# Fewer plain float32 units in a Perceiver layer, and two attention stages one step later

## The diff under test

One unit of each weight block is whole instead of two, so 20 are whole and 60 split. Accordingly the buffers for split weights grow from 10 to 12 and those for turned whole units shrink from 8 to 4; the four buffers for turned split units (`TURN_SLOTS`) stay. ScalarE issues the exponentials of a group two steps behind its scores instead of one, but for the last group. VectorE's part of the attention output (the plain copy and the low part) comes one step behind ScalarE's high part, under the new stage `OUT_LOW`, unless the output projection begins first.

```diff
--- before.py
+++ after.py
@@ -15,14 +15,14 @@
 TB = 4
 RAW_SLOTS = 6
 EARLY_SLOTS = 3
-WT_SLOTS = 10
+WT_SLOTS = 12
 TP_BANKS = 3
-WHOLE_SLOTS, TURN_SLOTS = 8, 4
+WHOLE_SLOTS, TURN_SLOTS = 4, 4
 TURN_LEAD, HIGH_LEAD, LOW_LEAD = 14, 10, 9
 REFILL = 12
 PREPARED = 16
 ATT_SLOTS = 5
-WHOLE_MOST, WHOLE_LEAST, FIRST_Q, LAST_DENSE = 2, 2, 4, 4
+WHOLE_MOST = 1
 LEAD = 3
 EPS = 1e-5
 MASKED = -1e30
@@ -64,8 +64,7 @@
         kind, i = BLOCKS[b]
         if kind == "ctx":
             return 0
-        most = i < FIRST_Q if kind == "q" else i >= NQ - LAST_DENSE if kind == "dense" else True
-        return WHOLE_MOST if most else WHOLE_LEAST
+        return WHOLE_MOST
 
     whole = [u % TB < whole_units(u // TB) for u in range(NU)]
     is_ctx = [u < NC for u in range(NU)]
@@ -106,8 +105,8 @@
         pT = sb("pT", [P, G * P])
         o_sb = sb("o_sb", [P, G * P])
         aT_full = sb("aT_full", [P, ATT_SLOTS, WHOLE_MOST, P])
-        aT_hi = sb("aT_hi", [P, ATT_SLOTS, TB - WHOLE_LEAST, P], F32R)
-        aT_lo = sb("aT_lo", [P, ATT_SLOTS, TB - WHOLE_LEAST, P], F32R)
+        aT_hi = sb("aT_hi", [P, ATT_SLOTS, TB - WHOLE_MOST, P], F32R)
+        aT_lo = sb("aT_lo", [P, ATT_SLOTS, TB - WHOLE_MOST, P], F32R)
         ident = sb("ident", [P, P])
         ident_b = sb("ident_b", [P, P], BF16)
         mask = sb("mask", [P, G, P], BF16)
@@ -265,17 +264,18 @@
 
         PROJ = [k for k in BLOCKS if k[0] in "kvq"]
         QK = [k for k in PROJ if k[0] != "v"]
-        COPY, XPOSE, SCORE, EXP, PROBS, VALUES, OUT = range(7)
+        COPY, XPOSE, SCORE, EXP, PROBS, VALUES, OUT, OUT_LOW = range(8)
         when = {}
         for k in PROJ:
             when[k, COPY], when[k, XPOSE] = last_unit[k] + 1, last_unit[k] + (2 if k == ("q", NQ - 1) else 3)
             if k[0] == "q":
                 start = last_unit["dense", k[1]] - TB + 1
                 when[k, SCORE] = when[k, XPOSE] + 2
-                when[k, EXP] = when[k, SCORE] + 1
+                when[k, EXP] = when[k, SCORE] + (1 if k == ("q", NQ - 1) else 2)
                 when[k, PROBS] = min(when[k, SCORE] + 5, start - 5)
                 when[k, VALUES] = min(when[k, PROBS] + 2, start - 3)
                 when[k, OUT] = min(when[k, VALUES] + 3, start - 1)
+                when[k, OUT_LOW] = min(when[k, OUT] + 1, start - 1)
         STEPS = range(NC, NU)
         AFTER_NORM = [0, NCTX]
 
@@ -871,7 +871,7 @@
                                             att_out[:].rearrange("p (q c a) -> p q c a", q=G, c=TB),
                                             s_inv[:, i, :].unsqueeze(2).unsqueeze(3).to_broadcast([P, G, TB, 32]),
                                             ALU.mult).then_inc(o_ready, 1)
-                for kind, i in due(step, OUT):
+                for kind, i in due(step, OUT_LOW):
                     a = i % ATT_SLOTS
                     dve.wait_ge(aT_hi_ready, i + 1)
                     w = whole_units(BLOCKS.index(("dense", i)))
```

## The program it belongs to

```python
def layer(x, ctx, w_qkv, w_dense, W_gate, W_up, W_down):      # x 128x512, ctx 2048x512
    # cross attention, keys and values are the context itself
    x = x + softmax(layernorm(x) @ ctx.T) @ ctx
    # causal attention with grouped heads, float32
    qkv = layernorm(x) @ w_qkv.T
    q, k, v = split(qkv, [4096, 5120])                         # 32, 8, 8 heads of 128
    s = where(causal, q @ k.T / sqrt(128), min)                # 4 query heads for each key head
    x = x + (softmax(s) @ v) @ w_dense.T
    # gated feed-forward, float16 weights
    h = silu(layernorm(x) @ W_gate.T) * (layernorm(x) @ W_up.T)
    return x + h @ W_down.T
```

## Baseline

| | |
|---|---|
| median of 3 runs | 168.41 us (166.71 to 169.19) |
| the profiled execution | 166.6 us, its span 164.6 us |
| TensorE busy | 150.9 us (92% of the span) |
| VectorE, ScalarE, GpSimd busy | 101.7, 84.9, 54.2 us |
| subtractions on GpSimd, L355 | x40, 1277 ns each, 50.3 us |
| high parts on ScalarE, L636 | x40, 630 ns each, 24.7 us |
| exponentials on ScalarE, L707 | x32, idle before them 19.7 us, for the negated maxima of L862 |
| VectorE's copy of the attention output, L878 | x8, idle before it 11.6 us, for ScalarE's high part of L720 |

### Its profile

One profiled execution on the slowest core, in us unless ns is written; L12 is line 12 of the kernel. 1 busy time (PEld: TensorE's weight loads), 2 busy tenths in 40 slices (PEclk: granted clock), 3 DMA queues, 4 the chain that ended last, 5 costly groups with the idle time before them and its releaser, 6 DMA issues.

```text
span 164.6 us, 2292 instructions
## 1 busy us (share of the span) xinstructions
PE 150.9 (92%) x764; PEld 105.9 (64%) x764; DVE 101.7 (62%) x195; ACT 84.9 (52%) x202; POOL 54.2 (33%) x54
## 2 busy tenths in 40 slices
PE   0879999999599999999999999999999983999993
PEld 0768887446355758776676767667676762345993
DVE  1757669995686595688787858877743135113332
ACT  3354558824026584683928558282837100996320
POOL 5100000569306443383563918265354101000000
PEclk9999999999999999999999999999999999699999
DMA  4999999999999999999999999999999100000001
GB/s 141 284 393 339 223 222 225 222 225 222 225 222 224 225 232 235 237 240 242 241 243 230 233 230 231 228 237 258 279 228 290 44 0 0 0 0 4 0 0 64
DMA packets 67979, 31.34 MB, mean 190 GB/s; under 512 B 23040, under 2 KB 66304, under 8 KB 67968
## 3 DMA queue, kind: packets, MB, share of 16 engines
q1 hardware_dynamic: 67968, 31.20, 92.2%
HBM read 25.43 MB, written 0.26 MB: 156 GB/s over the span
## 4 chain that ended last, share of the span: by engine, by line
PE 80%; issue 7%; DMA 5%; DVE 2%; ACT 2%; POOL 2%; SPq 1%; POOLq 0%; ACTq 0%
PE bank L437 18%; PE bank L583 8%; PE bank L389 7%; PE bank L484 6%; PE bank L453 6%; PE bank L455 6%; PE bank L454 6%; DMA raw<-in_ctx 5%; PE bank L527 4%; PE bank L382 3%; PE bank L544 3%; PE bank L493 2%; PE bank L606 2%; PE bank L604 2%; POOL wt_lo L355 2%
## 5 line engine op out<-in xcount | busy, mean ns | idle before, releaser
L355 POOL TENSOR_TENSOR wt_lo<-turned_split,wt_hi 128x512 fp32r<-128x512 f32 x40 | 50.3, 1277 | 69.0 <-ACT wt_hi L636 68.9
L636 ACT ACTIVATE wt_hi<-turned_split 128x512 fp32r<-128x512 f32 x40 | 24.7, 630 | 0.7 <-DVE turned_split L766 0.7
L766 DVE STREAM_TRANSPOSE turned_whole<-raw 128x512 f32<-128x512 f32 x34 | 22.6, 681 | 1.9 <-PE bank L437 1.8
L437 PE MATMUL bank<-turned_whole,xT_full 128*128 128x512 f32 x48 | 23.0, 594 | 0.3 <-ACT xT_full L673 0.3
L766 DVE STREAM_TRANSPOSE turned_split<-raw 128x512 f32<-128x512 f32 x34 | 22.5, 682 | 0.0
L707 ACT ACTIVATE p_sb<-bank,s_negmax 128x128 f32<-128x128 f32 x32 | 11.3, 365 | 19.7 <-DVE s_negmax L862 19.7
L382 PE MATMUL bank<-ident,raw 128*128 128x128 f32 x64 | 11.1, 311 | 5.4 <-DMA raw<-in_ctx 5.4
L628 ACT ACTIVATE wt_hi<-bank 128x512 fp32r<-128x512 f32 x16 | 9.6, 598 | 12.2 <-PE bank L382 12.2
L453 PE MATMUL bank<-wt_hi,xT_hi 128*128 128x512 f32 x34 | 15.7, 462 | 0.0
L773 DVE TENSOR_TENSOR wt_lo<-bank,wt_hi 128x512 fp32r<-128x512 f32 x16 | 11.0, 690 | 5.4 <-ACT wt_hi L628 5.3
L583 PE MATMUL bank<-ffn_wt,raw 128*128 128x512 f16 (+1 forms) x64 | 14.0, 378 | 0.2 <-ACT raw L642 0.2
(11 more groups left out here) (121 smaller groups left out, 274.4 us busy)
## 6 DMA issues: line engine op xcount, KB each, us to landing
raw<-in_L_attn_w_qkv SPq DMA_DIRECT2D x36, 256.0 KB, 7.1
raw<-in_L_attn_w_dense SPq DMA_DIRECT2D x32, 256.0 KB, 6.3
raw<-in_ctx SPq DMA_DIRECT2D x3, 1024.0 KB, 9.7
ffn_wt<-in_L_attn_w_qkv SPq DMA_DIRECT2D x12, 256.0 KB, 7.1
raw<-in_ctx SPq DMA_DIRECT2D x4, 256.0 KB, 4.9
x_sb<-in_x SPq DMA_DIRECT2D x1, 256.0 KB, 2.9
out<-raw SPq DMA_DIRECT2D x2, 128.0 KB, 1.8
ffn_wt<-in_L_ffn_W_gate SPq DMA_TRANSPOSE x1, 11.8
```

The lines of the kernel that those rows point to most:

```text
L355: nc.gpsimd.tensor_tensor(wt_lo[:, n_split[u] % WT_SLOTS, :], turned(u), wt_hi[:, n_split[u] % WT_SLOTS, :].bitcast(F32), ALU.subtract).th ...
L437: nc.tensor.matmul(dst[:], full, turned(u), start=first, stop=False).then_inc(unit_used, 1)
L636: nc.scalar.activation(wt_hi[:, n_split[u] % WT_SLOTS, :], turned(u), ACT.Copy).then_inc(turned_hi_ready, 1)
L766: nc.vector.transpose(turned(u).rearrange("p (j b) -> p j b", b=32), part).then_inc(unit_turned, 1)
```

## Forecast, written ahead of the run

The prediction took TensorE to bound the kernel where the change acts. It summed 168.4 - 2.6 (converted units) + 0.3 (preparation) to about 166.1 us and predicted 166.2 us, range 163.8 to 170.2 us.

## Timing with the edit

Run time went up by 2.0%.

The changed kernel takes 170.76 us (median of 4 runs, 170.07 to 173.19), the kernel before 167.64 us (median of 4, 166.71 to 169.19): a ratio of 1.0195, 95% interval 1.0131 to 1.0259. It is slower, and outside the predicted range of 163.8 to 170.2 us. Its mean granted TensorE clock was 0.96, where the others had 0.98 to 0.989, so a part of its length is a slow execution and not the change.

The account below looks back on a forecast made before the run.

Parts of the forecast that it names:

- The change saves TensorE 0.08 to 0.16 us in each of 20 converted units, about 2.6 us.: Attention stretch: each plain float32 unit made split saves TensorE 0.08 us alone, 0.16 behind another split unit; about 2.6 us.
- GpSimd's 7.6 us and ScalarE's added copies still fit into TensorE's 9.3 us.: Two blocks: GpSimd's six subtractions, some 7.6 us, and ScalarE's 20 more copies of 0.63 us fit beside TensorE's 9.3 us.
- idle total of 32.1 us: GpSimd's idle time behind ScalarE's copies before the change, taken as a sign that the added work fits.
- The later exponentials let one copy pass ahead.: Attention stage: later exponentials let one ScalarE copy go ahead of the wait for the negated maxima; no size given.
- The preparation costs 0.3 us.: Preparation: twelve subtractions instead of eight, VectorE's last turn ends near 41.4 us, second normalisation pushed back by 0.3 us.
- The way to the other side: Attention groups: engines in fixed order wait for each other; eight 0.8 us stalls cost 6.4 us, about 172.5 us; chance 0.16.

## Review

### Why the prediction was wrong

**The main cause.** The change gives GpSimd six subtractions in each period of eight units instead of four, and with that closes a ring of three engines, GpSimd, VectorE and ScalarE, that is longer than TensorE's work. Two links close it in the changed kernel, and each was shown by removing it alone. One is the wait for one of four turning buffers: VectorE turns the next weights only when GpSimd has used up earlier ones, and its score maxima stand behind that turn. With six buffers the changed kernel took 163.93 us instead of 170.76. The other is that VectorE's negation of the maxima, 0.17 us by itself, was held until GpSimd's running subtraction ended, 0.99 us in all. Made from PSUM instead of SBUF it took 0.16 us every time and the kernel 164.66 us. The ring took 10.03 us in the changed kernel, where the period was 9.52 us before the change and 9.24 and 9.2 us with one link opened. With the two attention stages put back the negation is not held (0.17 us), and the wait for a buffer closes a ring of 10.07 us without it.

**"The change saves TensorE 0.08 to 0.16 us in each of 20 converted units, about 2.6 us."** Right in price. Where nothing held TensorE the period fell from 9.52 to 9.24 us, 0.14 us for each of its two converted units, which over 20 units is 2.8 us. Both kernels with one link opened were faster than the kernel before, by 1.3% and 1.5% (ratios 0.9873 and 0.9854).

**"GpSimd's 7.6 us and ScalarE's added copies still fit into TensorE's 9.3 us."** This is the step that failed. The sizes were right: GpSimd's six took 7.5 us, and no engine but TensorE was busy for more than 8.2 of 10 us. But a sum of busy time tells whether an engine can keep up only when it never has to stand, and GpSimd stood for 2.54 us in each period, waiting for ScalarE's next high part, which lay behind exponentials, which lay behind the maxima, which lay behind GpSimd. 7.49 + 2.54 = 10.03 us. To see it, the 2.5 us from the negated maxima to the next start of GpSimd should have been added to its run, not compared with an idle total of 32.1 us. That total was slack only as long as it was not on the way back.

**"The later exponentials let one copy pass ahead."** With four buffers this was worth 0.04 us in a period: the changed units with the stages put back took 171.04 us at a period of 10.07 us, and the moved stages without the changed units 166.88 us, against 167.06 for the kernel before. The forecast gave them no term in the sum, but took them as help. They help only once buffers are no longer what closes the ring: with six buffers the period was 9.67 us with the old stages, where the maxima came just behind GpSimd's fifth subtraction and the negation was held for the whole sixth (1.23 to 1.26 us), and 9.21 us with the new ones.

**"The preparation costs 0.3 us."** Undersized. VectorE's last turn there ended at 41.9 us (41.4 was forecast), but the second normalisation piece was also held beside a subtraction (two pieces took 1.27 us instead of 0.61), and the first weight product started 1.43 us later. In the profiled execution TensorE's clock then stood at 0.52 of full speed from 46 to 52 us, and the first block took 5.29 us instead of 3.18. That the longer stand did this is not shown: with only the two stages moved TensorE stood for the same 1.67 us as before the change, and its clock was 0.76 from 46 to 52 us in the profiled execution. With 12 instead of 16 units prepared, the start was back at 45.57 us with a full clock, and the kernel still took 169.96 us, while the kernel with the negation made from PSUM began its weights as late as the changed one, at 46.85 us, and took 164.66. So the start is not the main cause: the ring took the lead back.

**The way to the other side** was named: VectorE cannot turn until GpSimd frees one of four buffers, so the maxima, the exponentials and the copies come late, with a stall of 0.8 us in each of eight groups and 172.5 us. That is the ring but for the held negation. Its loss against a kernel that has one link opened is 10.03 - 9.24 = 0.79 us in a period, but it binds in five of them, 4 us. The 0.8 us had not been worked out from any row, so that it agrees is luck. This way got a chance of 0.16, on the strength of the busy sums. Added up without the hold, the ring from GpSimd's start back to itself is 9.21 us: two subtractions 2.50, VectorE to the maxima 3.99, negation 0.20 with its start, exponentials 1.42 with theirs, attention output 0.37, high part 0.65, start of GpSimd 0.08. That is no less than TensorE's 9.2 us, so there was no slack in it, and any hold counts in full. Three of the eight negations already took 0.47, 0.77 and 0.78 us in the kernel before, where the other five took 0.17; that was the sign to look for.

**What stays open.** The kernel with the PSUM negation is 6.1 us faster than the changed one (5.6 us if each is set against the kernel before as it was timed beside it), of which the middle accounts for 4.0 us. In the profiled executions the rest goes with TensorE's clock behind the normalisations, which differs between executions of like kernels; why it fell in one and not in the other, and how much of the 2 us between the medians it is, was not settled.

### What to carry to other kernels

When work moves to an engine that seems half idle, ask what that engine waits for, and follow the chain until it comes back to the same engine: if its length per period, work plus all the links that run one after the other, is above the bottleneck's period, the busy shares say nothing. Count the buffers that one engine frees for another together with every operation that stands behind that wait in program order, here four buffers and the score maxima. And look in such a chain for a tiny operation whose longest duration is far above its median.

### What the runs showed of the hardware

A VectorE operation on SBUF can be held by GpSimd without a wait in the profile: it shows as duration. The 128x4 negation took 0.17 us when GpSimd was idle, 0.99 us in the middle of the changed kernel and up to 1.31 us with six buffers, ending within 0.06 us of the end of a subtraction wherever the two were compared; with its input in PSUM it took 0.16 us in all eight cases. A TENSOR_TENSOR of 128x1 from two SBUF tensors (L833) went from 0.16 to 0.99 us the same way. The Trainium skill's "SBUF — State Buffer" (section "Who interferes with whom") says that VectorE in a two-port mode, or with two SBUF inputs against a reading GpSimd, takes an exclusive lock on a shared port pair, and that the other fully blocks. The ends that coincide, the 128x1 case with its two SBUF inputs and the free PSUM case agree with it; that the negation, which has one SBUF input, ran in a two-port mode is shown by no run here. Not every operation of VectorE is held: its turns of 128x512 from SBUF to SBUF took 698 ns in the mean in the changed kernel and 682 ns in the kernel before.

TensorE's clock is not a function of the stand ahead of it alone: after 2.94 us of waiting for the normalised input it was 0.52 over the next 6 us in the changed kernel, and after 2.95 us at the same place it was 1.00 in the kernel whose negation reads PSUM. After 1.67 us it was 1.00 in the kernel before, and 0.76 from 46 to 52 us in the same kernel with the two attention stages moved.
